# Adapter products of a four-layer kernel on both halves of the partitions, with its bias moved into a row added by VectorE

**Profile.** One profiled execution on the slowest core, in us unless ns is written; L12 is line 12 of the kernel. 1 busy time (PEld: TensorE's weight loads), 2 busy tenths in 40 slices (PEclk: granted clock), 3 DMA queues, 4 the chain that ended last, 5 costly groups with the idle time before them and its releaser, 6 DMA issues.

```text
span 419.7 us, 8875 instructions
## 1 busy us (share of the span) xinstructions
PE 382.3 (91%) x2278; PEld 343.3 (82%) x2279; DVE 325.6 (78%) x720; ACT 257.1 (61%) x617; POOL 184.7 (44%) x285
## 2 busy tenths in 40 slices
PE   7797795999999899999999999999999999969891
PEld 5786684989988898989898989898998989857660
DVE  0268898898759898979894898989894948794443
ACT  1532564566848595958685595959583855744651
POOL 0103270516346473737370646465643707553442
PEclk9898996999999999999999999999999999998997
DMA  6997594739168675868685659594955713332524
GB/s 209 327 352 198 195 352 90 252 59 284 30 237 138 232 151 207 178 235 140 216 167 169 112 123 267 119 272 101 277 104 226 141 15 44 66 51 34 83 27 100
DMA packets 43726, 69.01 MB, mean 164 GB/s; under 512 B 9266, under 2 KB 35890, under 8 KB 39602
## 3 DMA queue, kind: packets, MB, share of 16 engines
q1 hardware_dynamic: 30194, 55.46, 37.1%
q0 software_dynamic: 12784, 12.32, 25.0%
q10 hardware_dynamic: 720, 0.87, 0.6%
HBM read 64.41 MB, written 4.19 MB: 163 GB/s over the span
## 4 chain that ended last, share of the span: by engine, by line
PE 47%; DVE 17%; ACT 9%; issue 9%; DMA 8%; POOL 7%; SPq 2%; ACTq 1%; POOLq 0%; DVEq 0%
PE o_ps L1030 13%; PE h_ps L1002 10%; PE l2o_ps L1002 4%; DMA x_sb<-in_rows 3%; PE l2h_ps L1002 3%; PE l2h_ps L1080 3%; POOL rstd L407 3%; DMA p_plus<-edges 3%; DVE stats L775 2%; ACT r L543 2%; PE l_ps L1137 2%; PE l_ps L1116 2%; PE l_ps L1138 2%; DVE r L769 2%; PE l_ps L1129 2%
## 5 line engine op out<-in xcount | busy, mean ns | idle before, releaser
L1030 PE MATMUL o_ps<-wo_sb,hT 128*128 128x256 f32 x512 | 117.3, 384 | 2.3 <-DVE f L798 2.3
L1030 PEld LDWEIGHTS o_ps<-wo_sb,hT 128*128 128x128 f32 x512 | 96.2, 192 | 15.0 <-issue 2.5
L543 ACT ACTIVATE r<-r,norm_shift,rstd 128x256 f32<-128x256 f32 x96 | 52.5, 594 | 82.9 <-POOL norm_shift L409 80.7
L404 POOL TENSOR_TENSOR veps<-mv,eps_sb 128x2 f32<-128x2 f32 x34 | 16.0, 471 | 179.1 <-DVE mv L782 178.0
L1002 PE MATMUL h_ps<-xT_hi,wi_lo 128*128 128x256 f32 x256 | 74.2, 290 | 7.6 <-DVE wi_lo L834 3.8
L1002 PE MATMUL h_ps<-xT_lo,wi_hi 128*128 128x256 f32 x256 | 73.0, 285 | 0.0
L1002 PE MATMUL h_ps<-xT_hi,wi_hi 128*128 128x256 f32 x256 | 72.9, 285 | 0.0
L574 ACT ACTIVATE hT<-h_ps,wo_sb 128x256 f32<-128x256 f32 x128 | 53.0, 468 | 19.1 <-PE h_ps L1002 12.8
L1002 PEld LDWEIGHTS h_ps<-xT_hi,wi_lo 128*128 128x128 f32 x256 | 49.6, 194 | 9.3 <-issue 7.1
L1002 PEld LDWEIGHTS h_ps<-xT_lo,wi_hi 128*128 128x128 f32 x256 | 49.7, 194 | 0.1
L1002 PEld LDWEIGHTS h_ps<-xT_hi,wi_hi 128*128 128x128 f32 x256 | 49.7, 194 | 0.0
(11 more groups left out here) (131 smaller groups left out, 920.2 us busy)
## 6 DMA issues: line engine op xcount, KB each, us to landing
wo_sb<-in_wo SPq DMA_DIRECT2D x15, 1028.0 KB, 7.3
wi_sb<-in_wi SPq DMA_DIRECT2D x15, 1024.0 KB, 5.1
xT_sb<-in_xT SPq DMA_DIRECT2D x16, 256.0 KB, 2.8
x_sb<-in_x SPq DMA_DIRECT2D x16, 256.0 KB, 6.0
rows_sb<-in_rows SPq DMA_DIRECT2D x16, 256.0 KB, 6.8
x_sb<-in_rows POOLq DMA_DIRECT2D x16, 256.0 KB, 7.8
x<-in_rows POOLq DMA_DIRECT2D x16, 256.0 KB, 6.2
y<-in_rows POOLq DMA_DIRECT2D x15, 256.0 KB, 6.4
```

The costliest lines, as they stand in the source:

```text
L404: nc.gpsimd.tensor_tensor(veps[k][:], mv[k][:, :, 1], eps_sb[k][:], ALU.add).then_inc(done, 1)
L543: nc.scalar.activation(r[k][:, s], r[k][:, s], ACT.Identity, bias=shift[k][:, s:s + 1], scale=rstd[k][:, s:s + 1]).then_inc(norm_act[k], 1)
L1030: mm = nc.tensor.matmul(o_ps[:, s, :], hT[at.buf][:, it, s * P:(s + 1) * P], wo_sb[at.buf][:, it * H:(it + 1) * H], start=(it == 0), stop= ...
```

**Starting point.**

| | before |
|---|---|
| time, median of 3 runs | 421.04 us (420.98 to 421.62) |
| the profiled execution's own time | 421.63 us |
| its span | 419.7 us |
| TensorE busy | 382.3 us (91%) |
| TensorE weight loads | 343.3 us (82%) |
| VectorE busy | 325.6 us (78%) |
| ScalarE busy | 257.1 us (61%) |
| GpSimd busy | 184.7 us (44%) |
| mean granted TensorE clock | 0.974 |
| chain that ended last | TensorE 47%, VectorE 17%, ScalarE 9%, issue 9%, DMA 8%, GpSimd 7% |

**Task.**

```python
x = L0(x, itok_B_0_7)     # expert MLP 256 -> 1024 -> 256, residual, layer norm
x = L1(x, condB_dt)       # stencil on the 256 x 256 grid, relu
x = L2(x, itok_B_0_2)     # one of two short MLPs (c = 0, 1) or a longer one (c = 2), residual, layer norm
# L3, an adapter with an expert chosen per item (domain_id = itok_B_0_15)
hidden = gelu(einsum('bsd,ad->bsa', x, down_W) + down_b)
expert_out = einsum('bsa,boa->bso', hidden, expert_W[idx]) + expert_b[idx][:, None, :]
hidden = where(valid, expert_out, hidden) + domain_emb[idx][:, None, :]
hidden = einsum('bsa,da->bsd', hidden, up_W) + up_b
y = layernorm(hidden + x) * ln_gamma + ln_beta
```

**Modification.** The down product becomes, for each k, two matmuls with a 128x64 weight tile; the first writes rows 0 to 127 of the item to partitions 0 to 63, the second rows 128 to 255 to partitions 64 to 127. `hid` and `hid2` are then 128 x 128. The expert matrix stands twice on the diagonal of the 128x128 weight and is applied in one matmul of 128 columns. The up product is two matmuls with 64x128 weight tiles, one on each half of the partitions, each writing 256 columns to a PSUM bank of its own; the second bank is that of the x2 transpose, so two waits are added. The constant-1 partition is gone: up_b is loaded as a fifth row, added once to layer 2's beta row, and VectorE adds that row to x3 for each item in a second 128x512 operation.

```diff
@@
-G2_ROW, B2_ROW, G3_ROW, B3_ROW = range(4)
+G2_ROW, B2_ROW, G3_ROW, B3_ROW, UP_ROW = range(5)
@@
-LN_STEPS, LN_RESID, LN_STATS = {0: 7, 2: 6, 3: 2}, 1, {0: 5, 2: 5, 3: 1}
+LN_STEPS, LN_RESID, LN_STATS = {0: 7, 2: 7, 3: 2}, 1, {0: 5, 2: 5, 3: 1}
@@
-        down_sb = sb("down_sb", [P, KT, P])
+        down_sb = sb("down_sb", [P, KT, A3])
@@
-        hid = sb("hid", [P, S])
-        hid2 = sb("hid2", [P, S])
+        hid, hid2 = sb("hid", [P, P]), sb("hid2", [P, P])
@@
-        x2t_ps = ps("x2t_ps", [P, KT, S])
...
-        l3_ps = ps("l3_ps", [P, KT, S])
+        pair_ps = ps("pair_ps", [P, 2, KT, S])
+        l3_ps, x2t_ps, up_ps = pair_ps[:, 0], pair_ps[:, 1], pair_ps[:, :, 0]
@@
-                nc.scalar.activation(hid[:], l3_ps[:, 0, :], ACT.Gelu, bias=down_b_sb[:]).then_inc(down_act, 1)
+                nc.scalar.activation(hid[:], l3_ps[:, 0, 0:P], ACT.Gelu, bias=down_b_sb[:]).then_inc(down_act, 1)
@@
-                nc.scalar.activation(hid2[:], l3_ps[:, 1, :], ACT.Identity, bias=shift3[:]).then_inc(exp_act, 1)
+                nc.scalar.activation(hid2[:], l3_ps[:, 1, 0:P], ACT.Identity, bias=shift3[:]).then_inc(exp_act, 1)
@@ add_layer2_beta
-                one = slice(A3, A3 + 1)
-                nc.vector.tensor_tensor(up_sb[one, :], up_sb[one, :], rows_sb[one, B2_ROW], ALU.add).then_inc(up_bias_done, 1)
+                nc.vector.tensor_tensor(rows_sb[:, B2_ROW], rows_sb[:, B2_ROW], rows_sb[:, UP_ROW], ALU.add
+                                        ).then_inc(up_bias_done, 1)
@@ layer3_residual
-                residual(3, at, l3_ps, x3[at.buf])
+                residual(3, at, up_ps, x3[at.buf])
@@ VectorE step
-                    affine(2, l3, rows_sb[:, G2_ROW], None, x3[l3.buf])
+                        dve.wait_ge(up_bias_done, 1)
+                    affine(2, l3, rows_sb[:, G2_ROW], rows_sb[:, B2_ROW], x3[l3.buf])
@@ down_product
                 for k in range(KT):
-                    mm = nc.tensor.matmul(l3_ps[:, 0, :], down_sb[:, k, :], x3T[:, k, :],
-                                          start=(k == 0), stop=(k == KT - 1))
+                    for s in range(ST):
+                        mm = nc.tensor.matmul(l3_ps[s * A3:(s + 1) * A3, 0, 0:P], down_sb[:, k, :],
+                                              x3T[:, k, s * P:(s + 1) * P], start=(k == 0), stop=(k == KT - 1))
@@ expert_product
-                nc.tensor.matmul(l3_ps[:, 1, :], w3_sb[at.buf][:, 0:P], hid[:], start=True, stop=True
+                nc.tensor.matmul(l3_ps[:, 1, 0:P], w3_sb[at.buf][:, 0:P], hid[:], start=True, stop=True
@@ up_product
+                pe.wait_ge(x2_lo_done, min(at.n + 2, B) if isinstance(at.n, int) else at.n + 2)
                 for s in range(ST):
-                    mm = nc.tensor.matmul(l3_ps[:, s, :], hid2[:, s * P:(s + 1) * P], up_sb[:], start=True, stop=True)
+                    half = slice(s * A3, (s + 1) * A3)
+                    mm = nc.tensor.matmul(up_ps[:, s], hid2[half, :], up_sb[half, :], start=True, stop=True)
@@ TensorE step
                     wait(pe, x2_lo_done, l2.n)
+                    wait(pe, ln_step[3], LN_STEPS[3] * (l2.n - 2) + LN_RESID)
                     transpose(x2t_ps, x2[l2.buf], x2t_mm)
...
-                        pe.wait_ge(up_bias_done, 1)
@@ host
+    for half in (slice(0, A3), slice(A3, P)):
+        w3[:E3, half, half], w3[:E3, half, P], w3[E3, half, half] = l3["expert_W"].transpose(0, 2, 1), l3["expert_b"], np.eye(A3)
+        emb[:, half, 0] = l3["domain_emb"]
+    down, down_b = l3["down_W"].T, np.tile(l3["down_b"], 2).reshape(P, 1)
+    up = np.tile(l3["up_W"].T, (2, 1))
```

More of the change, by code:

```diff
@@ L127, in program @@
         b2a_sb = sb("b2a_sb", [P, NA])
-        rows_sb = sb("rows_sb", [P, 4, H])
-        down_sb = sb("down_sb", [P, KT, P])
+        rows_sb = sb("rows_sb", [P, 5, H])
+        down_sb = sb("down_sb", [P, KT, A3])
         down_b_sb = sb("down_b_sb", [P, 1])
@@ L862, in add_layer2_beta @@
             def add_layer2_beta():
-                dve.wait_ge(w3_loaded, 48)
-                one = slice(A3, A3 + 1)
-                nc.vector.tensor_tensor(up_sb[one, :], up_sb[one, :], rows_sb[one, B2_ROW], ALU.add).then_inc(up_bias_done, 1)
+                nc.vector.tensor_tensor(rows_sb[:, B2_ROW], rows_sb[:, B2_ROW], rows_sb[:, UP_ROW], ALU.add
+                                        ).then_inc(up_bias_done, 1)
             def derivative_sum(at):
@@ L1240 @@
     w3, emb = np.zeros((E3 + 1, P, P + 1), f32), np.zeros((E3, P, 1), f32)
-    w3[:E3, :A3, :A3], w3[:E3, :A3, P], w3[E3, :A3, :A3] = l3["expert_W"].transpose(0, 2, 1), l3["expert_b"], np.eye(A3)
-    w3[:, A3, P] = 1.0
-    emb[:, :A3, 0] = l3["domain_emb"]
-    down, down_b, up = np.zeros((H, P), f32), np.zeros((P, 1), f32), np.zeros((P, H), f32)
-    down[:, :A3], down_b[:A3, 0], up[:A3], up[A3] = l3["down_W"].T, l3["down_b"], l3["up_W"].T, l3["up_b"]
+    for half in (slice(0, A3), slice(A3, P)):
[3 more added lines that the diff above has]
+    up = np.tile(l3["up_W"].T, (2, 1))
     consts, ends = stencil_constants()
@@ L1252 @@
         "w2": w2, "w2_sr": blocks_of_rows(l2["w2_sr"]), "b2a": l2["b1_sr"].reshape(NA, P).T, "b2b": b2b, "rows2": rows2,
-        "rows": np.stack([l2["gamma"], l2["beta"], l3["ln_gamma"], l3["ln_beta"]]),
+        "rows": np.stack([l2["gamma"], l2["beta"], l3["ln_gamma"], l3["ln_beta"], l3["up_b"]]),
         "cols2": np.stack([l2["gamma"].reshape(KT, P).T, l2["beta"].reshape(KT, P).T], axis=1),
```

**Forecast.** The prediction took TensorE to bound long-branch steps and the last item, with VectorE nearly full in short-branch steps. It summed 421.0 - 4.5 - 0.8 + 0.7 = 416.4 us and said 416.6 us, range 412.8 to 420.8.

**After the run.** Run time went down by 0.58%.

The changed kernel takes 418.53 us (median of seven runs, 417.07 to 419.48) against 420.98 us before (seven runs): ratio 0.9942, 95% interval 0.9923 to 0.996. It is 2.45 us faster, inside the predicted range, and the forecast gain was 4.4 us.

What follows compares the result with a forecast made beforehand.

Steps and rivals of the forecast that it cites:

- TensorE's saving per item: Down, up and expert products on TensorE: halved tiles save 0.75 us per item where TensorE decides, less than the full 1.07.
- 4.5 us were forecast for the six: Four long-branch steps plus two steps in which no new item enters: 0.75 us saved in each, 4.5 us together.
- Short-branch steps: Steps with a shorter layer-2 branch: VectorE's added pass takes them from 21.05 to about 21.1 us; about eight give zero.
- TensorE run without a gap in the steady stretch: Steady stretch: TensorE never idles; down, up and expert products take 2.15 us an item.
- The last item: Chain to the end: halved outer products and two shorter ScalarE passes give about 0.8 us.
- The way to the slower side: Shape switches, serial tiles, 0.3 us more VectorE in eight short steps and the x2 transpose wait: 423 us; slower 0.14.
- The sum: Whole kernel: 421.0 - 4.5 - 0.8 + 0.7 = 416.4 us, stated as 416.6 us.
- Its 0.7 us for short steps: Term of the sum: 0.7 us added; the short-step text says about eight steps give zero, at most 1 us lost.

**Why the forecast had the direction right and nearly twice the size.**

- **Main cause.** The gain of 2.45 us is the small tiles': with the same data layout and 128x128 zero-padded weights the kernel took 420.86 us, level with before (420.98). The traces place 2.0 us of it: 0.90 in the last item, where TensorE's products are waited for, 0.64 in the four long-branch steps, and about 0.5 in the three steps ahead of the last item. What else the change brings, the halved expert product and two shorter ScalarE passes against one more VectorE pass, comes to nothing within the measurement.
- **TensorE's saving per item, forecast 0.75 us: the step that was mis-sized.** The four long-branch steps shortened by 0.30 us each, 1.20 in all, and the two steps in which no new item enters by 0.23 together, where 4.5 us were forecast for the six. Of the 0.30 us, 0.21 is the expert product on half the columns (0.22 us to the next product instead of 0.43), so little is left for down and up. Their halves do run side by side, which the forecast had doubted for the down product: with both products issued twice, the second set cost 0.44 us for down and 0.37 for up, where series would be 0.86. But each product lies between products of another tile shape, and the weight loads wait 0.33 us before it and 0.17 (down) to 0.38 us (up) after it instead of running under the matmul ahead; with padded 128x128 weights and the same semaphore waits they stand idle around up only on the way out, for 0.15 us. From the stencil's last pair to the second pass of the output product the trace has 1.41 us before, 1.43 after, and 1.44 with padded 128x128 weights: the up product saves nothing in the flow. The forecast named this cost and put too little on it. "Mode switching requires drain", says the Trainium skill, TensorEngine Tiling (Array Packing), Tiling Modes, Key Properties; those idle weight loads agree with it.
- **Short-branch steps, forecast to give nothing or to lose up to 1 us: right.** Seven of them went from 148.39 to 148.74 us. The reason was right as well: VectorE's idle time ahead of its hB_lo operation (the low part of layer 2's hidden values), about 0.5 us in five of them, fell to zero in six of the seven. Another operation of 0.6 us in the same place lengthened these steps by 0.57 us each, 4.0 of the 5.6 us by which the span grew, while the long ones hid it. And with the down and up products issued twice, about 0.8 us more for TensorE, a short step grew by 0.15 us and a long one by 0.70. It was not the whole reason. With the pass left out, hB_lo moved ahead in short steps (20.72 to 20.84 us in five of seven) and long steps gave most of it back, for 417.71 us in all, not told apart from 418.53. TensorE waits in short steps for edge rows brought by a DMA, 4.8 us in the seven of them against 2.8 before; that this is the second limit is read from the waits, not shown by a run. The forecast had TensorE run without a gap in the steady stretch; in short steps those 2.8 us were there before the change.
- **The last item, forecast 0.8 us: right, a little small.** From down product to statistics it went from 4.92 to 3.84 us, 1.08 less; 0.90 of that goes back when the weights are padded to 128x128 again. In that chain every product is waited for, so a shape change has nothing to disturb.
- **The way to the slower side did not occur.** It had shape changes eat all that TensorE saves, VectorE add 0.3 us to each short step, and the new wait, of the transpose of x2 for the residual that reads the shared bank, hold TensorE. The first came true for the up product alone. The short steps lost 0.05 us each. At that transpose no matmul of the changed kernel waits, and two weight loads wait 0.6 us in all, for the stencil's result and not for the residual.
- **The sum.** Its terms give 416.4 us and the forecast says 416.6, with no term for the 0.2. Its 0.7 us for short steps is more than its own eight steps of 0.05 us and less than its limit of 1 us; 0.35 were measured.

How the total splits between the beta pass and the halved expert product stays open: a difference of 0.8 us between medians with overlapping intervals doesn't settle it. Part of what the single traces differ by is the clock's and not the change's. The first hB_lo starts at 71.8 and 71.9 us in the two traces with a mean granted clock of 0.97 over the first 60 us, at 72.3 to 72.5 us in the three with 0.94 (the kernel before is one), and at 73.1 us in the one with 0.91 (padded weights).

**What to carry to other kernels.**

Small tiles that run side by side halve the cost of one more set of products, but here a single short product between products of another shape gave most of that back at the two changes of shape. By these runs they pay where the product's result is waited for with nothing behind it, and a second set in a row costs half; that several different products standing together would gain as much was not tried. Before moving work from a full engine to another, compare both engines' step time, not their busy share: here VectorE was at 78% and had 0.5 us to spare ahead of hB_lo in most short steps. When a removed cost gives less than an added one takes, look for a second limit just behind the first.

**What the runs showed of the hardware.**

For f32 with 64-wide tiles, one more set of eight 128x64 passes of 128 columns took 0.44 us and one more of four 64x128 passes of 256 columns 0.37 us, beside a granted clock of 1.00 (2.4 GHz) from 203 to 300 us, in the changed kernel and in the one with both products issued twice. "Up to 2×" is what the Trainium skill gives for one dimension of at most 64 (TensorEngine Tiling (Array Packing), Overview, Theoretical Speedup). A second set against its 0.86 us in series agrees with it; the first set of the up product stays far from 2, at 0.69 us and a start 0.09 us late. Unexpected was how much a shape change costs. An estimate from these rows is 0.4 to 0.5 us around the up product, in and out: 0.32 + 0.09, or 0.86 - 0.37 with nothing saved in the end. Around the down product it is about 0.26 us, the 0.42 us that a set saves less the 0.16 by which a long step is shorter than with padded weights.
